# A gated cross-attention block on Trainium2: Q and K projections from float32r halves, denominators copied out of the shared bank, and a new plan of the small pieces

## The chip, the cores and the metric

The kernel runs on one core of one Trainium2 chip. Its time is device microseconds from start to end of one execution; the median of three runs before the change is 1440.33 us (1439.82 to 1441.51). The trace comes from one profiled execution.

## The reference, cut to what matters

x has 2048 tokens of 256 features, the context 1601 tokens of 256. There are 16 heads of 64, and a feed-forward part of 768 with simulated quantisation.

```python
q = layernorm(x)
Q = einsum('bsm,hmd->bhsd', q, Wq)
K = einsum('bsm,hmd->bhsd', ctx, Wk)
V = einsum('bsm,hmd->bhsd', ctx, Wv)
A = softmax(einsum('bhsd,bhtd->bhst', Q, K) / sqrt(64), axis=-1)
x = x + tanh(g_xattn) * (concat_heads(A @ V) @ Wo)

h = act_qdq(layernorm(x))                    # act_qdq: 16-bit grid, scale from the tensor's largest value
up, gate = act_qdq(h @ dq(w_up).T), act_qdq(h @ dq(w_gate).T)   # dq: 4-bit blocks of 32
o = act_qdq(act_qdq(gate * fixed16(sigmoid(gate))) * up)
out = x + tanh(g_ffn) * (o @ dq(w_down).T)
```

## The kernel before, in words

The order of the work is written out by hand for each engine; semaphores tie the engines together. There is a prologue (transposing context and normalised x, K and Q of the first pair, the first row maxima), then eight windows, one for each pair of heads, and then the feed-forward part. Windows 1 to 6 are three turns of a loop of two.

A window (`window`) has 52 steps. The queries come in four chunks of 512, the keys in 13 tiles of up to 128, and a step `i` is one key tile `t = i % 13` of one chunk `c = i // 13`. For each step TensorE computes scores of both heads (`scores`, three float32r products from halves, a fourth for the shift of the maxima in the first two tiles of a chunk), ScalarE takes the exponential into a ring of four (`exp`, L545), TensorE multiplies the values into bank `ob` (`values`), and GpSimd adds the exponentials of a chunk up in SBUF, `psum_p` (`add`, L444 and L448), for the denominators.

Exponentials need a row maximum first. `unit_scores` gives maxima a chunk ahead: a unit is two matmuls into the one pair of banks `mb`, and VectorE's reduction of it (`unit_max`, L665) frees `mb` for the next unit. 16 units make a chunk; `TWO_UNITS` says how many units go with each pair of steps. The loop body handles two steps, and TensorE's order in it is: first unit, scores of both steps, second unit, the desk piece of the even step, third unit, values of two steps, a fourth unit, the desk piece of the odd step.

A desk piece is a small job that goes through one PSUM bank, `desk`, one after the other. `PREP_AT` and `D_AT`, `OA_AT`, `OB_AT`, `T_AT` give the step of each:

- K0 to K3, Q0 to Q3, V0 to V3 prepare the next pair: a projection, then ScalarE and VectorE split the result into halves.
- D0 to D3 sum the denominators over the partitions. Then VectorE normalises (L711 to L724) in four quarters of 128 columns: a reciprocal in the bank (L717), then the copied output `o_sb` times it (L720).
- Oa and Ob of each chunk multiply with `w_o` and VectorE adds to `xacc` (L701). T1 to T3 and T0 turn the negated maxima into a row, which ScalarE copies and a DMA of SyncE spreads. A prime is a piece of the chunk 3 of the pair before.
- W0 to W7 turn the feed-forward weights in the last window, where VectorE also quantises them (`quantise_weights`, L726) and takes statistics of the second layernorm.

TensorE waits before each desk piece until the one before it has left the bank (`desk_free`). VectorE does in each two-step: the first maximum, the desk piece held over from the odd step before, then further maxima, the desk piece of the even step, and in between quarters, two in a two-step:

```python
normalise(p * CHUNKS + (c - 1), q, p, "D3'" if c == 0 else f"D{c - 1}")
```

K and Q projections are two float32 products for each piece (L1024 to L1028), from `ctxT` and `xnT`.

Of the kernel before, what the change touches and what calls it, by code (L numbers as in the profile page):

```python
# [13 lines left out]
S = 2048  # L14
# [32 lines left out]
ACT_TURNED = [0, 2, 4, 6, 8]  # L47
DVE_TURNED = [n for n in range(N_TURNED) if n not in ACT_TURNED]
# [4 lines left out]
TURNED_AT = [36, 37, 38, 39, 48, 49, 50, 51]  # L53
LAYERNORM_AT = [36, 37, 40, 44, 48, 50]
# [22 lines left out]
FIRST.update({D_AT[0]: "Q2+", OA_AT[0]: "Q3+"})  # L77
# [5 lines left out]
TWO_UNITS = [3, 2, 2, 4, 3, 2, 2, 2, 2, 3, 3, 2, 2]  # L83
# [35 lines left out]
def quarters_at(d, first=False):  # L119

    return [(c, q) for c in range(1 if first else 0, CHUNKS) for q in range(4)
            if TT * (c // 2) + D_AT[c % 2] // 2 + q // 2 == d]
# [5 lines left out]
def gated_block(nc, x, ctx, g_xattn, g_ffn, wq, wk, wv, wo, w_gate, w_up, w_down, out):  # L128
    whole = ExitStack()
    with whole:  # L130
# [53 lines left out]
        xnT = sb("xnT", [P, KT, S])  # L184
        ctxT = sb("ctxT", [P, KT, TE])
        pair_buffers(1)
# [3 lines left out]
        o_sb = sb("o_sb", [P, 2, CHUNK])  # L190
        shift = sb("shift", [P, 2, CHUNK], F32R)
        shift_one = sb("shift_one", [P, P], F32R)
        w_qkv = [sb(f"w_{n}", [P, KT, P]) for n in "qkv"]
        w_o = sb("w_o", [P, M])
# [62 lines left out]
        turned = sem("turned")  # L257
        took_act, took_dve = sem("took_act"), sem("took_dve")
# [49 lines left out]
        def turned_to(n):  # L308

            kt, c = (n // 4, n % 4) if n < 8 else (n % 2, n % 8 // 2)  # L310
            dst = ctxT if n < 8 else xnT if n < 16 else xq_hi
# [30 lines left out]
        def _(sp):  # L342
# [21 lines left out]
            def window(p, b, first=False, last=False):  # L364
# [9 lines left out]
                else:  # L374
# [3 lines left out]
                    sp.dma_start(w_nat[:, FT:2 * FT, :], w_up.rearrange("(j p) m -> p j m", p=P)).then_inc(wf_in[1], 16)  # L378
                if not first:
# [3 lines left out]
                for c in range(1, CHUNKS):  # L383
                    send_shift(p, c)
# [29 lines left out]
        def _(pool):  # L414
# [38 lines left out]

            window(0)
# [17 lines left out]
        def _(act):  # L472
# [7 lines left out]
            def desk_piece(p, name, b):  # L480
# [25 lines left out]
                if k == "V":  # L506
# [15 lines left out]

            act.wait_ge(consts, 1)
# [3 lines left out]
            for name in PROLOGUE:  # L527
                if name == "K2":
# [5 lines left out]
                if name == "Q0":  # L534
                    take_turned(8, *turned_to(8))
                desk_piece(-1, name, 0)

# [20 lines left out]
            def window(p, b, first=False, last=False):  # L558
                order = desk_order(first, last)
                for d in range(STEPS // 2):  # L560
# [5 lines left out]
                    if 2 * d in order:  # L566
                        desk_piece(p, order[2 * d], 1 - b)
                    if (2 * d + 1) % TT == 0:
# [70 lines left out]
        def _(dve):  # L639
# [70 lines left out]

            def normalise(done, q, p, name):  # L711
# [11 lines left out]
                elif isinstance(p, int) and p == PAIRS:  # L723
# [36 lines left out]

            for n in range(1, 8, 2):
                take_turned(n, *turned_to(n))
            layernorm_stats(range(TOK), 0)
            for name in ("K0", "K1"):
                desk_piece(-1, name, 0)
            dve.wait_ge(sd_ready, 1)
            nc.vector.reciprocal(rs[:, :], sd[:, :]).then_inc(rs_ready, 1)
            dve.wait_ge(rs_ready, 1)
            for j in range(TOK):
                nc.vector.tensor_scalar(xn[:, j, :], xacc[:, j, :], mv[:, j, 0:1], rs[:, j:j + 1],  # L770
                                        ALU.subtract, ALU.mult).then_inc(xn_ready, 1)
                if j == 7:
                    take_turned(9, *turned_to(9))
# [3 lines left out]
            for n in range(10, 14):  # L777
                take_turned(n, *turned_to(n))
            desk_piece(-1, "Q0", 0)
            for n in range(14, 16):  # L780
                take_turned(n, *turned_to(n))
# [8 lines left out]
            def window(p, b, first=False, last=False):  # L790
                order = desk_order(first, last)
                held = None
                for d in range(STEPS // 2):
                    units, quarters = units_of_two(d, last), quarters_at(d, first)

                    def normalise_one():
                        if quarters:
                            c, q = quarters.pop(0)
                            normalise(p * CHUNKS + (c - 1), q, p, "D3'" if c == 0 else f"D{c - 1}")

                    second = quarters and quarters[0][1] > 0
# [4 lines left out]
                    if second:  # L806
                        normalise_one()
# [7 lines left out]
                    if not second:  # L815
                        normalise_one()
# [7 lines left out]
                if last:  # L824
                    desk_piece(*held)
# [141 lines left out]
        def _(pe):  # L967
# [4 lines left out]
            def copied_out(n):  # L972

                if n in ACT_TURNED:
                    pe.wait_ge(took_act, ACT_TURNED.index(n) + 1)
                else:
                    pe.wait_ge(took_dve, DVE_TURNED.index(n) + 1)
# [13 lines left out]
            def desk_piece(p, name, b):  # L991
# [5 lines left out]
                if k in "QKV":  # L997
                    q, _ = prepared(p, name, b)
                    if n == 0:

                        pe.wait_ge({"Q": wq_in, "K": wk_in, "V": wv_in}[k], q * 32 + 32)
# [3 lines left out]
                if k == "D":  # L1005
                    done = p * STEPS + (0 if name.endswith("'") else TT * (n + 1))
                    pe.wait_ge(added, done)
                if k == "O":
                    n = int(name[2])
                    if not name.endswith("'"):  # L1010
                        pe.wait_ge(wo_in, p * 16 + 16)
                if k == "T":
# [11 lines left out]
                if k in "QK":  # L1024
                    src, w = (xnT, w_qkv[0]) if k == "Q" else (ctxT, w_qkv[1])
                    c0, cols = (n * CHUNK, CHUNK) if k == "Q" else k_cols(n)
                    for kt in range(KT):
                        last = mm(bank[:, 0:cols], w[:, kt, :], src[:, kt, c0:c0 + cols], kt == 0, kt == KT - 1)  # L1028
# [226 lines left out]
```

## Time and profile before

| | |
|---|---|
| median of three runs | 1440.33 us |
| profiled execution | 1437.77 us |
| its span | 1436.0 us |
| mean granted TensorE clock | 0.962 of full |
| TensorE matmul busy | 1297.6 us (90%) |
| VectorE busy | 963.1 us (67%) |
| ScalarE busy | 596.7 us (42%) |
| GpSimd busy | 930.9 us (65%) |
| DMA, mean over the span | 10 GB/s |

A span is from the first to the last instruction. A matmul's duration in a timeline includes its way through the array, so the spacing of starts says what it costs, and durations add up to more than the time. PE is TensorE, PEld its weight loads, DVE is VectorE, ACT ScalarE, POOL GpSimd, SP SyncE. Almost every matmul has line L970, a helper, so groups are told apart by tile.

The windows run from about 58 to 1234 us, the feed-forward part to the end. Matmuls of float32 are shown as two instructions for each product.

### The profile page before, as it was taken

To read this page: it belongs to the slowest core of one execution; us is meant where nothing else is said; L and a number is where in the kernel's file an instruction comes from. 1 tells how busy PE (TensorE), PEld (TensorE's weight loads), DVE (VectorE), ACT (ScalarE), POOL (GpSimd) and SP (SyncE) were. 2 spreads that over 40 slices of the span, in tenths; PEclk is the share of its full clock that TensorE was granted. 3 is DMA by queue.
4 is the path that set the end of the run, shared out by engine and by line. 5 is a ranking of instruction groups with operands and counts; after the bars stand their busy time and mean duration, and the time that the engine had idled before them with its cause. 6 is when DMAs were issued, how large, how long until landed. Compare 5 with 4: busy or idle time off the path is not lost.

```text
span 1436.0 us, 20122 instructions
## 1 busy us (share of the span) xinstructions
PE 1297.6 (90%) x7026; PEld 686.4 (48%) x7026; DVE 963.1 (67%) x1278; ACT 596.7 (42%) x717; POOL 930.9 (65%) x407
## 2 busy tenths in 40 slices
PE   5899999999999999999999999999998789599238
PEld 3444444444445445444444545454544334277127
DVE  6766667666766566666666676666767885658982
ACT  3244444444444344444444344444343334247730
POOL 0177787778787777788778777887787787301100
PEclk8999999999999999999999999999999999799669
DMA  4000000000000000000000000000001000000001
GB/s 119 8 4 1 1 12 5 1 1 11 6 2 1 3 15 1 1 1 16 1 1 1 17 1 1 1 16 1 1 1 48 1 1 1 22 0 1 0 0 59
DMA packets 24434, 13.86 MB, mean 10 GB/s; under 512 B 13962, under 2 KB 24076, under 8 KB 24332
## 3 DMA queue, kind: packets, MB, share of 16 engines
q1 hardware_dynamic: 24332, 12.53, 3.2%
q8 instruction: 61, 1.00, 0.3%
q14 instruction: 41, 0.34, 0.1%
HBM read 10.29 MB, written 2.10 MB: 9 GB/s over the span
## 4 chain that ended last, share of the span: by engine, by line
PE 63%; DVE 29%; issue 3%; ACT 2%; POOL 1%; DMA 0%; DVEq 0%; SPq 0%; POOLq 0%
PE scores L970 19%; PE desk L970 17%; PE ob L970 15%; DVE mx L665 11%; PE mb L970 11%; DVE desk L717 8%; DVE lanes L844 1%; POOL psum_p L448 1%; DVE o_sb L720 1%; DVE xacc L701 1%; DVE gate L942 1%; ACT up L624 1%; PE scores L987 1%; DVE gate L915 1%; DVE st L645 1%
## 5 line engine op out<-in xcount | busy, mean ns | idle before, releaser
L448 POOL TENSOR_TENSOR psum_p<-psum_p,ring 128x1024 f32<-128x1024 f32 (+1 forms) x352 | 837.1, 2378 | 168.4 <-ACT ring L545 131.7
L665 DVE TENSOR_REDUCE mx<-mb 128x2 f32<-128x800 f32 x499 | 495.6, 993 | 295.6 <-PE mb L970 295.5
L545 ACT ACTIVATE ring<-scores 128x1024 f32<-128x1024 f32 (+1 forms) x416 | 403.8, 1022 | 398.8 <-PE scores L970 398.8
L970 PE MATMUL ob<-ring,v_pair 128*64 128x512 f32 (+1 forms) x1664 | 405.8, 607 | 0.2 <-ACT o_sb L556 0.2
L970 PE MATMUL mb<-k_hi,q_hi 64*128 64x400 f32 x998 | 214.2, 425 | 39.8 <-DVE mx L665 25.5
L970 PEld LDWEIGHTS mb<-k_hi,q_hi 64*128 64x128 f32 x998 | 93.8, 184 | 265.5 <-DVE mx L665 159.6
L970 PEld LDWEIGHTS ob<-ring,v_pair 128*64 128x64 f32 (+1 forms) x1664 | 103.3, 136 | 193.5 <-issue 141.7
L444 POOL TENSOR_TENSOR psum_p<-ring 128x1024 f32<-128x1024 f32 x32 | 75.5, 2360 | 149.2 <-ACT ring L545 136.6
L970 PE MATMUL scores<-q_hi,d_hi 64*128 64x512 f32 (+1 forms) x832 | 167.0, 397 | 0.0
L970 PE MATMUL scores<-q_hi,d_lo 64*128 64x512 f32 (+1 forms) x832 | 166.1, 394 | 0.0
L970 PE MATMUL scores<-q_lo,d_hi 64*128 64x512 f32 (+1 forms) x832 | 166.1, 394 | 0.0
L717 DVE RECIPROCAL desk<-desk 128x128 f32<-128x128 f32 x128 | 122.8, 959 | 8.4 <-PE desk L970 7.8
L970 PEld LDWEIGHTS scores<-q_hi,d_lo 64*128 64x128 f32 (+1 forms) x832 | 77.9, 182 | 19.8
L970 PEld LDWEIGHTS scores<-q_hi,d_hi 64*128 64x128 f32 (+1 forms) x832 | 77.8, 183 | 14.3 <-issue 2.9
L970 PEld LDWEIGHTS scores<-q_lo,d_hi 64*128 64x128 f32 (+1 forms) x832 | 77.8, 183 | 10.6
L970 PE MATMUL desk<-w_o,o_sb 128*128 128x256 f32 x248 | 70.1, 405 | 0.4 <-DVE o_sb L720 0.4
L970 PE MATMUL desk<-xnT,w_q 128*128 128x512 f32 x124 | 63.3, 634 | 0.8 <-issue 0.8
L970 PE MATMUL scores<-xq_hi,w_hl 128*128 128x512 f32 x192 | 61.6, 402 | 2.0 <-DVE xq_lo L901 2.0
L468 POOL TENSOR_SCALAR ring<-ring 128x2048 int32<-128x2048 f32 x6 | 13.3, 2211 | 72.8 <-ACT ring L620 72.8
L510 ACT ACTIVATE v_pair<-desk 128x512 f32<-128x512 f32 x23 | 13.8, 599 | 110.4 <-PE desk L970 110.4
L844 DVE TENSOR_REDUCE lanes<-gate 128x1 f32<-128x2048 f32 x18 | 41.1, 2286 | 18.3 <-ACT gate L596 17.9
L970 PE MATMUL desk<-w_v,ctxT 128*128 128x128 f32 (+1 forms) x400 | 52.4, 282 | 0.0
(166 smaller groups left out, 1049.7 us busy)
## 6 DMA issues: line engine op xcount, KB each, us to landing
xacc<-in_x SPq DMA_DIRECT2D x4, 512.0 KB, 6.5
out<-xacc SPq DMA_DIRECT2D x4, 512.0 KB, 2.9
v_pair<-in_ctx SPq DMA_DIRECT2D x2, 768.0 KB
w_k<-in_L_xattn_Wk SPq DMA_DIRECT2D x16, 64.0 KB, 2.1
w_q<-in_L_xattn_Wq SPq DMA_DIRECT2D x16, 64.0 KB, 2.0
w_v<-in_L_xattn_Wv SPq DMA_DIRECT2D x16, 64.0 KB, 2.1
w_o<-in_L_xattn_Wo SPq DMA_DIRECT2D x8, 128.0 KB, 2.1
shift<-nmT SPq DMA_DIRECT2D x64, 2.0 KB
```

The lines of the kernel that those rows point to most:

```text
L444: nc.gpsimd.tensor_tensor(acc, ring[:, (i - 1) % RING, :], ring[:, i % RING, :], ALU.add).then_inc(added, 2)
L448: nc.gpsimd.tensor_tensor(acc, acc, ring[0:rows, i % RING, :], ALU.add).then_inc(added, 1)
L545: nc.scalar.activation(ring[0:rows, i % RING, :], sc[i % 2][0:rows, :], ACT.Exp, scale=SCALE)\
L624: nc.scalar.activation(up[:, it, :], up[:, it, :], ACT.Copy, bias=ROUND, scale=scb[:, UP, 1:2]).then_inc(u_rnd, 1)
L645: nc.vector.bn_stats(st[:, j, :], xacc[:, j, :]).then_inc(ln_stats, 1)
L665: nc.vector.tensor_reduce(mx[:, :, j, u], bank[:, :, 0:MPIECES[u][1]], AX.X, ALU.max)\
L701: nc.vector.scalar_tensor_tensor(out=dst, in0=bank.rearrange("p (a m) -> p a m", m=M), scalar=tg[:, 0:1], in1=dst, op0=ALU.mult, op1=ALU.add)\
L717: nc.vector.reciprocal(desk[:, cols], desk[:, cols]).then_inc(den_inv, 1)
L720: op = nc.vector.tensor_tensor(o, o, desk[:, cols], ALU.mult)
L844: nc.vector.tensor_reduce(lanes[:, n, it:it + 1], src, AX.X, ALU.max, apply_absolute_value=True).then_inc(lane_max, 1)
L915: nc.vector.scalar_tensor_tensor(out=gate[:, it, :], in0=int_s[it % 2], scalar=SIG - 1, in1=int_a[it % 2], op0=ALU.min, op1=ALU.mult).then ...
L970: return nc.tensor.matmul(out_, lhsT, rhs, start=start, stop=stop, skip_group_check=onto)
```

## The change

1. **Q from halves.** The normalised x is kept as `xn_hi` and `xn_lo` in place of `xnT`. In the prologue ScalarE copies all eight turned pieces out (float32r) and VectorE subtracts to make `xn_lo`. The weights are split for each pair: `q_weights_high` on ScalarE behind step 21, `q_weights_low` on VectorE behind step 25. A Q piece is six float32r products, three for each half of the features.
2. **K from halves, from pair 1 on.** GpSimd splits the context once, before its first addition; `k_weights_high` and `k_weights_low` split the weights behind steps 5 and 7.
3. **Denominators.** ScalarE copies the D piece out of the bank into `rden` in SBUF and frees the bank. VectorE's `scale_values` inverts a quarter of `rden` and multiplies `o_sb` by it, one quarter in each of four two-steps: quarter 0 behind the even desk piece, quarters 1 to 3 between the first and the second maximum. O pieces wait for a new semaphore, `o_scaled`. The last D3' behind the windows stays as it was.
4. **Plan.** O pieces come later (steps 16, 18 and 22, 24 of a cycle of 26 in place of 6, 8 and 18, 20), V0 to V2 earlier, K and Q to other steps; `TWO_UNITS`, `TURNED_AT` and `LAYERNORM_AT` are new. SyncE sends the first shift of a window ahead of the load of `w_o`.

```diff
-TURNED_AT = [36, 37, 38, 39, 48, 49, 50, 51]
-LAYERNORM_AT = [36, 37, 40, 44, 48, 50]
+TURNED_AT = [26, 30, 32, 34, 36, 38, 46, 47]
+LAYERNORM_AT = [36, 37, 45, 46, 50, 51]
-D_AT, OA_AT, OB_AT, T_AT = (2, 14), (6, 18), (8, 20), (9, 21)
-PREP_AT = {0: "V3+", 7: "V0", 10: "K0", 12: "K1", 19: "V1", 22: "K2", 24: "K3",
-           26: "Q0", 33: "V2", 36: "Q1", 38: "Q2", 48: "Q3"}
+D_AT, OA_AT, OB_AT, T_AT = (2, 14), (16, 22), (18, 24), (9, 21)
+PREP_AT = {0: "V3+", 4: "V0", 6: "V1", 8: "V2", 10: "K0", 12: "K1",
+           26: "K2", 30: "K3", 32: "Q0", 36: "Q1", 38: "Q2", 46: "Q3"}
+WQ_HIGH_AT, WQ_LOW_AT = 10, 12
+WK_HIGH_AT, WK_LOW_AT = 2, 3
-FIRST.update({D_AT[0]: "Q2+", OA_AT[0]: "Q3+"})
+FIRST.update({2: "Q2+", 4: "Q3+", 6: "V0", 8: "V1", OA_AT[0]: "V2"})
-TWO_UNITS = [3, 2, 2, 4, 3, 2, 2, 2, 2, 3, 3, 2, 2]
+TWO_UNITS = [2, 3, 3, 2, 2, 2, 2, 3, 3, 2, 2, 3, 3]
+def chunk_ended(d, first, ahead):
+    for c in range(1 if first else 0, CHUNKS):
+        if TT * (c // 2) + D_AT[c % 2] // 2 + ahead == d:
+            return c
+    return None
@@ gpsimd, ahead of window(0)
+            for kt in range(KT):
+                nc.gpsimd.tensor_copy(ctx_hi[:, kt, :], ctxT[:, kt, :]).then_inc(ctx_high, 1)
+            for kt in range(KT):
+                pool.wait_ge(ctx_high, kt + 1)
+                nc.gpsimd.tensor_tensor(ctx_lo[:, kt, :], ctxT[:, kt, :], ctx_hi[:, kt, :].bitcast(F32),
+                                        ALU.subtract).then_inc(ctx_split, 1)
@@ scalar, desk_piece
+                if k == "D":
+                    chunk = 0 if name.endswith("'") else int(name[1]) + 1
+                    act.wait_ge(desk_full, desk_before(p, name) + 1)
+                    if not (isinstance(p, int) and p == 0 and chunk == 1):
+                        act.wait_ge(o_scaled, p * CHUNKS + (chunk - 1))
+                    nc.scalar.activation(rden[:, :], desk[:, :], ACT.Copy).then_inc(desk_free, 1)
@@ vector
+            def scale_values(p, c, q):
+                cols, done = slice(q * P, (q + 1) * P), p * CHUNKS + (c - 1)
+                o = o_sb[:, (c - 1) % 2, cols]
+                if q == 0:
+                    dve.wait_ge(desk_free, desk_before(p, "D3'" if c == 0 else f"D{c - 1}") + 1)
+                    dve.wait_ge(o_copied, done + 1)
+                nc.vector.reciprocal(rden[:, cols], rden[:, cols]).then_inc(den_inv, 1)
+                dve.wait_ge(den_inv, done * 4 + (q + 1))
+                op = nc.vector.tensor_tensor(o, o, rden[:, cols], ALU.mult)
+                if q == 3:
+                    op.then_inc(o_scaled, 1)
...
+                    units = units_of_two(d, last)
                     for chunk, n in units[:1]:
                         unit_max(p * CHUNKS + chunk, n, False)
                     if held:
                         desk_piece(*held)
-                    if second:
-                        normalise_one()
+                    for q in (1, 2, 3):
+                        c = chunk_ended(d, first, q)
+                        if c is not None:
+                            scale_values(p, c, q)
                     for chunk, n in units[1:3]:
                         unit_max(p * CHUNKS + chunk, n, False)
                     if 2 * d in order:
                         desk_piece(p, order[2 * d], 1 - b)
-                    normalise_one()
+                    c = chunk_ended(d, first, 0)
+                    if c is not None:
+                        scale_values(p, c, 0)
@@ tensor, desk_piece
+                if k == "Q":
+                    cols = slice(n * CHUNK, (n + 1) * CHUNK)
+                    terms = [(w, x_, kt) for kt in range(KT)
+                             for w, x_ in ((wq_hi, xn_hi), (wq_lo, xn_hi), (wq_hi, xn_lo))]
+                    for m, (w, x_, kt) in enumerate(terms):
+                        last = mm(bank[:, :], w[:, kt, :], x_[:, kt, cols], m == 0, m == len(terms) - 1)
+                if k == "K" and not (isinstance(p, int) and p == -1):
+                    c0, cols = k_cols(n)
+                    terms = [(w, x_, kt) for kt in range(KT)
+                             for w, x_ in ((wk_hi, ctx_hi), (wk_lo, ctx_hi), (wk_hi, ctx_lo))]
+                    for m, (w, x_, kt) in enumerate(terms):
+                        last = mm(bank[:, 0:cols], w[:, kt, :], x_[:, kt, c0:c0 + cols], m == 0, m == len(terms) - 1)
```

## Rows read from the trace of the kernel before

**Rows 1.** Windows: stretch and length, busy us PE, PEld, DVE, ACT, POOL; clock, DMA
```profile
100.00:1090.00 990.00, 972.37 (x5433) 482.78 (x5431) 655.94 (x842) 423.01 (x517) 769.95 (x326) 1.00 0.02 6
1090.00:1236.00 146.00, 120.94 (x661) 55.50 (x657) 104.89 (x150) 55.22 (x65) 114.29 (x47) 0.96 0.01 2
```

**Rows 2.** Waits of PE, 100 to 1090 us: total us, times, longest
```profile
PE mb L970 <- DVE mx L665: 3.8, 9, 0.5
```

**Rows 3.** Timeline of PE around a K piece: start, us, instruction
```profile
380.50 1.98 PE L970 MATMUL desk<-ctxT,w_k 128*128 128x512 f32 x4
382.42 1.94 PE L970 MATMUL ob<-ring,v_pair 128*64 128x512 f32 x8
```

**Rows 4.** Timeline in the feed-forward products, a turn of three matmuls apart
```profile
1268.26 0.40 PE L970 MATMUL scores<-xq_lo,w_hl 128*128 128x512 f32 x1
...
1268.95 0.40 PE L970 MATMUL scores<-xq_lo,w_hl 128*128 128x512 f32 x1
```

**Rows 5.** Timeline of PE behind a D0 piece
```profile
541.16 0.45 PE L970 MATMUL mb<-k_hi,q_hi 64*128 64x402 f32 x2
541.53 1.08 PE L970 MATMUL desk<-psum_p,ones 128*64 128x512 f32 x4
542.44 1.89 PE L970 MATMUL ob<-ring,v_pair 128*64 128x512 f32 x8
544.26 0.45 PE L970 MATMUL mb<-k_hi,q_hi 64*128 64x400 f32 x2
...
546.10 0.45 PE L970 MATMUL mb<-k_hi,q_hi 64*128 64x400 f32 x2
...
548.35 0.45 PE L970 MATMUL mb<-k_hi,q_hi 64*128 64x402 f32 x2
...
550.30 0.45 PE L970 MATMUL mb<-k_hi,q_hi 64*128 64x402 f32 x2
...
551.84 0.45 PE L970 MATMUL mb<-k_hi,q_hi 64*128 64x400 f32 x2
```

**Rows 6.** Timeline of DVE in the same stretch
```profile
542.66 0.97 DVE L717 RECIPROCAL desk<-desk 128x128 f32<-128x128 f32 x1
543.66 0.29 DVE L720 TENSOR_TENSOR o_sb<-o_sb,desk 128x128 f32<-128x128 f32 x1
543.87 0.96 DVE L717 RECIPROCAL desk<-desk 128x128 f32<-128x128 f32 x1
...
545.06 0.98 DVE L665 TENSOR_REDUCE mx<-mb 128x2 f32<-128x800 f32 x1
545.97 0.96 DVE L717 RECIPROCAL desk<-desk 128x128 f32<-128x128 f32 x1
```

**Rows 7.** Timeline of POOL in the same stretch
```profile
544.36 9.93 POOL L448 TENSOR_TENSOR psum_p<-psum_p,ring 128x1024 f32<-128x1024 f32 x4
```

**Rows 8.** Groups by line: busy us, mean ns of one; idle before, releaser
```profile
L720 DVE TENSOR_TENSOR o_sb<-o_sb,desk 128x128 f32<-128x128 f32 x128 | 36.9, 288 | 4.4
...
L744 DVE TENSOR_TENSOR w_nat<-w_nat,winv 128x768 f32<-128x768 f32 x4 | 7.1, 1764 | 0.0
L747 DVE TENSOR_SCALAR w_nat<-w_nat 128x768 f32<-128x768 f32 x4 | 7.0, 1758 | 0.0
L749 DVE TENSOR_TENSOR w_nat<-w_nat,wsc 128x768 f32<-128x768 f32 x4 | 7.0, 1738 | 0.0
...
L744 DVE TENSOR_TENSOR wd_nat<-wd_nat,winv 128x768 f32<-128x768 f32 x2 | 1.8, 950 | 0.0
L749 DVE TENSOR_TENSOR wd_nat<-wd_nat,wsc 128x768 f32<-128x768 f32 x2 | 1.8, 948 | 0.0
...
L747 DVE TENSOR_SCALAR wd_nat<-wd_nat 128x768 f32<-128x768 f32 x2 | 1.0, 551 | 0.0
...
L448 POOL TENSOR_TENSOR psum_p<-psum_p,ring 128x1024 f32<-128x1024 f32 (+1 forms) x352 | 837.1, 2378 | 168.4 <-ACT ring L545 131.7 <-POOL psum_p L448 0.4
```

**Rows 9.** Timeline of PE at the end of the last window
```profile
1234.02 1.97 PE L970 MATMUL desk<-psum_p,ones 128*64 128x512 f32 x4 [4.54 <-POOL psum_p L448]
```

More of the change, by code:

```diff
@@ L46 @@
 N_TURNED = 24
-ACT_TURNED = [0, 2, 4, 6, 8]
-DVE_TURNED = [n for n in range(N_TURNED) if n not in ACT_TURNED]
 N_WT = 8
@@ L382, in window @@
                     sp.dma_start(w_o[:, :], wo_v[p]).then_inc(wo_in, 16)
-                for c in range(1, CHUNKS):
+                for c in range(2, CHUNKS):
                     send_shift(p, c)
@@ L534, in _ @@
                 if name == "Q0":
-                    take_turned(8, *turned_to(8))
+                    for n in (8, 9):
+                        take_turned(n, *turned_to(n))
                 desk_piece(-1, name, 0)
+                if name == "Q0":
+                    for n in range(10, 16):
+                        take_turned(n, *turned_to(n))
             def exp(p, i):
@@ L567, in window @@
                         desk_piece(p, order[2 * d], 1 - b)
+                    if d == WK_HIGH_AT and not last:
+                        k_weights_high(p + 1)
+                    if d == WQ_HIGH_AT and not last:
+                        q_weights_high(p + 1)
                     if (2 * d + 1) % TT == 0:
@@ L722, in normalise @@
                     op.then_inc(desk_free, 1)
-                elif isinstance(p, int) and p == PAIRS:
+                else:
                     op.then_inc(o_norm, 1)
@@ L772, in _ @@
                 if j == 7:
-                    take_turned(9, *turned_to(9))
+                    lower_half(8)
+                    lower_half(9)
             for name in ("K2", "K3"):
                 desk_piece(-1, name, 0)
-            for n in range(10, 14):
-                take_turned(n, *turned_to(n))
+            for n in range(10, 12):
+                lower_half(n)
             desk_piece(-1, "Q0", 0)
-            for n in range(14, 16):
-                take_turned(n, *turned_to(n))
+            for n in range(12, 16):
+                lower_half(n)
             for n in range(UNITS):
@@ L793, in window @@
                 for d in range(STEPS // 2):
[L794 to L801, printed above, removed]
+                    units = units_of_two(d, last)
                     for chunk, n in units[:1]:
@@ L811, in window @@
                         desk_piece(p, order[2 * d], 1 - b)
-                    normalise_one()
+                    c = chunk_ended(d, first, 0)
+                    if c is not None:
+                        scale_values(p, c, 0)
                     for chunk, n in units[3:]:
                         unit_max(p * CHUNKS + chunk, n, False)
-                    if not second:
-                        normalise_one()
+                    if d == WK_LOW_AT and not last:
+                        k_weights_low(p + 1)
+                    if d == WQ_LOW_AT and not last:
+                        q_weights_low(p + 1)
                     held = (p, order[2 * d + 1], 1 - b) if 2 * d + 1 in order else None
@@ L972, in copied_out @@
             def copied_out(n):
[L974 to L975 removed]
+                if n < 8 and n % 2 == 0:
+                    pe.wait_ge(took_act, n // 2 + 1)
                 else:
[L977 removed]
+                    pe.wait_ge(took_dve, n // 2 + 1 if n < 8 else n - 3)
             def turn(n):
@@ L999, in desk_piece @@
                     if n == 0:
-                        pe.wait_ge({"Q": wq_in, "K": wk_in, "V": wv_in}[k], q * 32 + 32)
+                        if k == "Q":
+                            pe.wait_ge(wq_low, q + 1)
+                        elif k == "K" and not (isinstance(p, int) and p == -1):
+                            pe.wait_ge(wk_low, q)
+                            pe.wait_ge(ctx_split, KT)
+                        else:
+                            pe.wait_ge({"K": wk_in, "V": wv_in}[k], q * 32 + 32)
                 if k == "W":
```

64 lines of the change are left out of this document (50 added, 14 removed).

## The prediction, made before the changed kernel ran

> **What bounds the kernel now.** I read the table by stage first [rows 1]. Between 100 and 1090 us TensorE is busy for 972 of 990 us at granted clock 1.00, while VectorE has 656, GpSimd 770 and ScalarE 423. Nearly all of the windows of the first seven pairs of heads run there, so in that stage TensorE's order of work is the time. The list of TensorE's waits there [rows 2] adds that VectorE made it wait 3.8 us in all, in nine places of half a microsecond. Two things follow. Matmul time that goes is gained in full, and VectorE, a third idle, can be late by some tenths of a microsecond for nothing, but not by much more: there is one bank for the row maxima (`mb`), so each unit of scores waits until VectorE has reduced the unit before it. The rest of the reading is how near that coupling is to its edge: timelines of one K piece, and of one stretch behind a denominator piece on three engines.
>
> **Projections from halves.** A Q or K piece is now two float32 products of 512 columns: it starts at 380.50 and the value matmuls behind it at 382.42, so 1.92 us [rows 3]. The new form is six float32r matmuls with 128 rows and 512 columns, which the feed-forward stage already has: three of them take 1268.26 to 1268.95, 0.23 each [rows 4], so 1.39 us for six. That saves 0.53 us a piece. Pieces that run in the bound stage: 4 Q for each of the pairs 1 to 7 and Q2, Q3 of pair 0, which is 30; K0 to K2 of the pairs 1 to 7, which is 21. K3 has 66 columns and counts as nothing. 51 x 0.53 = 27.0 us less; bounds 23 to 28 if a tenth is lost around a piece or nothing is.
>
> What the halves add is covered: on ScalarE two copies of weights and four of denominators in each window of 52 steps stand behind exponentials on an engine that is busy 43% of the stage [rows 1]. On GpSimd four instructions of 1602 columns split the context; at 2.38 us for 1024 columns with two inputs [rows 8] that is at most 15 us, and GpSimd's first addition comes only behind the first exponential. If that cover went, the K pieces of pair 1 would wait, which come some 30 us later still.
>
> **Denominators.** Before, VectorE inverts the denominators in the bank and multiplies out of it: quarters of 1.00 + 0.20 us from start to start (542.66, 543.66, 543.87) [rows 6]. Now ScalarE copies the bank away, the bank is free some 4 us earlier, and VectorE inverts and multiplies in SBUF. No TensorE wait on the bank stood in [rows 2], so that freedom gains nothing by itself. But the product changes its kind: both inputs are in SBUF. Before, one was in PSUM, and 128 products had a mean of 288 ns with GpSimd adding all the while [rows 8]. VectorE's instructions that take more than one stream from SBUF are seen in the trace only in the quantiser: on `w_nat`, while GpSimd adds, they take 1764, 1758 and 1738 ns; of the same shape on `wd_nat`, after GpSimd's additions, 950, 551 and 948 [rows 8]. That is (5260 - 2449) / 3 = 0.94 us of wait per instruction, where one GpSimd addition is 2.38 us and four stand back to back (544.36, 9.93 us) in the stretch where the products will be [rows 7]. I take w = 0.94 us for the wait of each product. Its ends: 0, as the 288 ns row has it, and 1.5 us, where each product falls into the first half of an addition.
>
> What w does to TensorE, worked out for D0 (the piece is at 541.53 [rows 5]). Spacings on VectorE: maximum 0.91, reciprocal 1.00, product 0.20 [rows 6]. On TensorE: unit 0.29, the scores of two steps 6 x 0.23 = 1.40, so the second unit of a two-step is due 1.69 behind the first; where only the maximum stands between, units are 1.54 apart (550.30, 551.84) [rows 5]. In the new plan D0's two-step has three units and quarter 0 behind its third maximum. That maximum starts about 0.4 behind its unit, quarter 0 ends at 0.4 + 0.91 + 1.00 + w + 0.20, and the next two-step begins 0.29 + 1.87 = 2.16 behind the unit: VectorE is 0.33 + w late for it. That one has three units too, and quarter 1 between its first and second maximum. A unit follows the start of the maximum before it by 1.05 (545.06 and 546.10), so the second unit goes at 1.69 or, if later, 1.38 + w. The second maximum starts at 0.33 + w + 0.91 + 1.20 + w, and the third unit goes at 3.5 + 2w. TensorE, which has only Oa3' (half of a K piece, about 1.0) ahead of that unit, would be there at 3.0. Stall: 0.5 us for w = 0, 2.5 for w = 1. The same sum for the others: behind D3' a V piece of 1.9 us covers more (0 and 1.6), behind D1 only K3 stands there (1.2 and 3.2), D2 is as D0. Quarter 3 falls into the two-step in which T2 or T3 closes, and delays the negated maxima that T waits for (0 and 1.5 together). A window: 2.2 us for w = 0, 11.3 for w = 1, so 0.55 + 2.28 w for each D piece; at 0.94 that is 2.7.
>
> Before, the stretch lost little: 546.10 is 0.15 later than 1.69 behind 544.26, and 550.30 is 0.26 later than 1.69 behind 548.35 [rows 5], and about 0.2 where a further unit follows an O piece; 0.7 for each D piece. Windows 0 to 6 have 27 D pieces: 27 x (2.7 - 0.7) = +54 us. The two-steps with three or four units elsewhere lose about 0.2 behind each O piece, in the new plan 1.9 us a window against 2.5: -4 us. Each product also keeps GpSimd off for 0.3 us, 5 us a window of an engine with 22% idle; nothing. The two subtractions for the low halves of the weights, some 0.4 + w each a window, stand at the end of two-steps in which V1 (1.9) or Ob0 (1.0) gives VectorE that time; without it, 2 x 1.3 a window more.
>
> **The last window** gains nothing, as it has no K or Q to prepare. TensorE is busy 121 of 146 us [rows 1]: VectorE's quantiser already holds the units up in its first half. Eight of its 16 products fall there, 8 x 0.94 = 7.5 us on an engine that is the bound most of the time: +6. Its end is GpSimd's, which TensorE waits for by 4.54 us [rows 9], so the later O pieces and earlier weight turns move nothing: 0. Bounds 0 and +12.
>
> **The prologue** is VectorE's. It gets one subtraction of 256 columns (0.42, by 128 columns in 288 ns and 768 in 950 [rows 8]) and eight subtractions for seven copies, about 0.7 more: +1, bounds 0 and +4.
>
> **Sum.** -27 + 54 - 4 + 6 + 1 = +30. The profiled execution took 1437.8 us, so 1467.8; the median of the runs shown is 2.6 above it, so 1470.
>
> The Trainium skill, SBUF — State Buffer, section Who interferes with whom, says that a VectorE instruction with two SBUF inputs and a GpSimd instruction that reads SBUF lock each other out, the later one until the earlier has ended. The pairs of `w_nat` and `wd_nat` agree in kind. By the rule alone, with GpSimd never idle, the wait would be half of an addition, 1.19 us, and the time that of the first rival below.
>
> **Rivals.**
> (1) The wait is longer than the quantiser's mean, since the additions stand back to back behind every D piece [rows 7]: half of 2.38 is 1.19. Then 27 x (0.55 + 2.71 - 0.7) = +69, the last window +8, and the whole -27 + 69 - 4 + 8 + 1 = +47: 1487. For it: 9.93 us for four without a gap. Against: stalls of TensorE delay the exponentials, so GpSimd runs dry and the next quarter finds it idle.
> (2) The other side: the products find the gaps, or one of 128 columns is not held at all. It decides from w below 0.5, where 27 x (2.28 w - 0.15) + 6 w + 1 just eats 27 + 4. At w = 0: -27 - 4 - 4 + 1 = -34, so 1406; at 0.25, about 1423. For it: 288 ns in all 128 cases so far, and quarters that are now spread over four two-steps. Against: that product had one input in PSUM, which is just what goes.
> (3) The halves save nothing, since a change of weights ahead of each of the six matmuls shows: 27 us more, 1497. The spacing of [rows 4] contains such changes, so nothing in the rows speaks for it.
>
> **How the numbers follow.** About 0.2%, 3 us, is what a measurement of this kernel can tell from no change. The forecast and its neighbourhood (w from 0.6 to 1.1) get 0.48, rival 1 gets 0.20, rival 2 gets 0.23, rival 3 gets 0.02, and 0.07 is for w near 0.5, where gain and loss cancel; of that, 0.04 is no change, 0.02 slower and 0.01 faster. Slower 0.48 + 0.20 + 0.02 + 0.02 = 0.72, same 0.04, faster 0.24. The likeliest case by itself reaches from 1447 to 1482. Both signs hold chance, so the range goes from 1413, which leaves the lower part of rival 2 outside, to 1498, above rival 1.
>
> **What would show it.** Right: Q and K pieces of six matmuls in 1.4 us; products of the denominators with a mean near 1.2 us and a maximum above 2 in place of 288 ns; TensorE's waits on the maxima grown from 3.8 us to tens of microseconds, at the third unit of the two-steps behind D0, D1 and D2; windows some 3.5 us longer. Wrong: products of 0.3 us throughout, or TensorE busy without waits between D and the O pieces; then the 27 us are on the table and the time is below 1425. A clock below full in the bound stage would add a loss that stands in no term here.

## The result, and the profile after

The changed kernel takes 1569.17 us (median; 1567.48 to 1571.76), the kernel before 1440.18: a ratio of 1.0895 with a 95% interval of 1.0876 to 1.0915. The forecast was 1470, in a range of 1413 to 1498. The sign came out; the loss is 129 us where 30 were foreseen.

The table by stage, for the stretch that answers to [rows 1] (columns as there; the stage is longer now, and 950 us of it are taken):

```profile
100.00:1050.00 950.00, 836.80 (x4693) 430.78 (x4693) 705.98 (x727) 375.32 (x472) 655.17 (x277) 0.97 0.02 4
```

TensorE is busy for 88% of it, where it was 98%, and its granted clock is 0.97 where it was 1.00. TensorE's waits in the same stretch (total us, times, longest) answer to the 3.8 us of [rows 2]:

```profile
PE mb L1052 <- DVE mx L715: 87.3, 75, 2.9
PE desk L1137 <- DVE nm L719: 12.9, 6, 2.2
PE desk L1137 <- DVE q_lo L731: 6.8, 6, 1.2
```

All three name VectorE. What VectorE does longer is in the groups by line (busy us, mean ns of one, idle before), and below them is what GpSimd does meanwhile:

```profile
L782 DVE TENSOR_TENSOR o_sb<-o_sb,rden 128x128 f32<-128x128 f32 x124 | 208.7, 1683 | 4.3
L780 DVE RECIPROCAL rden<-rden 128x128 f32<-128x128 f32 x124 | 116.5, 940 | 4.4 <-ACT rden L545 4.4
...
L770 DVE TENSOR_TENSOR wq_lo<-w_q,wq_hi 128x256 fp32r<-128x256 f32 x8 | 16.4, 2056 | 0.0
L764 DVE TENSOR_TENSOR wk_lo<-w_k,wk_hi 128x256 fp32r<-128x256 f32 x7 | 11.4, 1626 | 0.0
...
L795 DVE TENSOR_TENSOR o_sb<-o_sb,desk 128x128 f32<-128x128 f32 x4 | 1.1, 287 | 0.1
```

```profile
L463 POOL TENSOR_TENSOR psum_p<-psum_p,ring 128x1024 f32<-128x1024 f32 (+1 forms) x352 | 834.3, 2370 | 293.0 <-ACT ring L591 266.0
```

The product with both inputs in SBUF (L782) has a mean of 1683 ns; the four that still read a bank (L795) take 287, as all 128 did before [rows 8]. The reciprocal, with one input, moved to SBUF too and costs nothing more: 940 ns. The lower clock is a part of what the totals show: the same 7146 matmuls are busy for 1315.3 us here and for 1272.5 in the experiment that takes one input of the product away (below).

Three timelines of one place show how the loss comes about (start us, us, instruction, idle before). VectorE, quarters 0 and 1 behind the piece D1:

```profile
318.80 0.55 DVE L782 TENSOR_TENSOR o_sb<-o_sb,rden 128x128 f32<-128x128 f32 x1
319.27 0.98 DVE L715 TENSOR_REDUCE mx<-mb 128x2 f32<-128x804 f32 x1
320.18 0.94 DVE L780 RECIPROCAL rden<-rden 128x128 f32<-128x128 f32 x1
321.15 2.31 DVE L782 TENSOR_TENSOR o_sb<-o_sb,rden 128x128 f32<-128x128 f32 x1
323.38 0.98 DVE L715 TENSOR_REDUCE mx<-mb 128x2 f32<-128x800 f32 x1
```

GpSimd:

```profile
320.96 4.84 POOL L463 TENSOR_TENSOR psum_p<-psum_p,ring 128x1024 f32<-128x1024 f32 x2 [1.76 <-ACT ring L591]
```

TensorE:

```profile
320.36 0.41 PE L1052 MATMUL mb<-k_hi,q_hi 64*128 64x400 f32 x2
320.69 0.30 PE L1052 MATMUL desk<-ctx_hi,wk_hi 128*128 128x66 f32 x1
...
321.27 0.28 PE L1052 MATMUL desk<-ctx_lo,wk_hi 128*128 128x66 f32 x1
324.41 0.70 PE L1052 MATMUL mb<-k_hi,q_hi 64*128 64x400 f32 x2 [2.86 <-DVE mx L715]
325.04 3.68 PE L1052 MATMUL ob<-ring,v_pair 128*64 128x512 f32 x8
```

GpSimd begins an addition at 320.96, VectorE's product follows at 321.15 and ends at 323.46, when the first of the two additions (2.4 us) is over. The maximum stands behind it, and TensorE, which had only the K3 piece to do, waits for 2.86 us. Then its matmuls themselves are slow: eight value matmuls take 3.68 us, against 1.94 before [rows 3]. The table of stretches behind it, same columns as above:

```profile
324.40:330.40 6.00, 5.99 (x18) 2.54 (x20) 2.59 (x6) 0.00 (x0) 1.40 (x1) 0.50 0.00 0
330.40:340.00 9.60, 8.57 (x49) 4.09 (x45) 7.56 (x9) 4.75 (x6) 7.45 (x4) 1.00 0.01 2
```

The granted clock is 0.50 (1.2 GHz) for 6 us behind the wait and 1.00 (2.4 GHz) again after it. With the product replaced (experiment 1 below), the wait at this place is 0.81 us:

```profile
295.85 0.45 PE L1053 MATMUL mb<-k_hi,q_hi 64*128 64x400 f32 x2 [0.81 <-DVE mx L716]
```

So to hold one product for 2 us costs 2 us of waiting here, and the 6 us at half clock cost about 3 more (an estimate, half of 6).

### The profile page after: what moved, and what is told of

Same layout as the page of the kernel before. It is cut to its first block, busy times and chain, and to the rows that moved or that the text cites. A ratio compares the mean times of both kernels' runs of the same rounds, so it can differ in the third digit from the quotient of the medians.

```text
span 1568.9 us, 20555 instructions
## 1 busy us (share of the span) xinstructions
PE 1315.3 (84%) x7146; PEld 718.5 (46%) x7146; DVE 1149.3 (73%) x1294; ACT 623.4 (40%) x770; POOL 938.7 (60%) x411
## 3 DMA queue, kind: packets, MB, share of 16 engines
q8 instruction: 64, 1.05, 0.3%
## 4 chain that ended last, share of the span: by engine, by line
PE 49%; DVE 29%; issue 16%; ACT 2%; POOL 2%; DMA 1%; SPq 1%; DVEq 0%; ACTq 0%; POOLq 0%
PE ob L1052 15%; PE scores L1052 15%; DVE mx L715 12%; PE mb L1052 9%; PE desk L1052 9%; DVE rden L780 6%; DVE o_sb L782 2%; POOL psum_p L463 2%; DVE lanes L926 1%; DVE xacc L751 1%; DVE gate L1024 1%; ACT up L674 1%; DVE gate L997 1%; DMA xacc<-in_x 0%; DVE d_hi L742 0%
## 5 line engine op out<-in xcount | busy, mean ns | idle before, releaser
L463 POOL TENSOR_TENSOR psum_p<-psum_p,ring 128x1024 f32<-128x1024 f32 (+1 forms) x352 | 834.3, 2370 | 293.0 <-ACT ring L591 266.0
L715 DVE TENSOR_REDUCE mx<-mb 128x2 f32<-128x804 f32 (+1 forms) x498 | 493.1, 990 | 262.5 <-PE mb L1052 262.2
L1052 PE MATMUL ob<-ring,v_pair 128*64 128x512 f32 (+1 forms) x1664 | 424.0, 630 | 1.6 <-ACT ring L591 1.3
L1052 PE MATMUL mb<-k_hi,q_hi 64*128 64x402 f32 (+1 forms) x996 | 217.8, 433 | 132.7 <-DVE mx L715 124.9
L782 DVE TENSOR_TENSOR o_sb<-o_sb,rden 128x128 f32<-128x128 f32 x124 | 208.7, 1683 | 4.3
L1052 PE MATMUL scores<-q_hi,d_hi 64*128 64x512 f32 (+1 forms) x832 | 170.9, 406 | 0.3 <-DMA shift<-nmT 0.3
L1052 PE MATMUL scores<-q_lo,d_hi 64*128 64x512 f32 (+1 forms) x832 | 169.4, 402 | 0.0
L1052 PE MATMUL scores<-q_hi,d_lo 64*128 64x512 f32 (+1 forms) x832 | 169.3, 402 | 0.0
L780 DVE RECIPROCAL rden<-rden 128x128 f32<-128x128 f32 x124 | 116.5, 940 | 4.4 <-ACT rden L545 4.4
L1052 PEld LDWEIGHTS desk<-w_o,o_sb 128*128 128x128 f32 x248 | 42.8, 193 | 19.5 <-issue 16.1
```

The costliest lines, as they stand in the source:

```text
L463: nc.gpsimd.tensor_tensor(acc, acc, ring[0:rows, i % RING, :], ALU.add).then_inc(added, 1)
L715: nc.vector.tensor_reduce(mx[:, :, j, u], bank[:, :, 0:MPIECES[u][1]], AX.X, ALU.max)\
L780: nc.vector.reciprocal(rden[:, cols], rden[:, cols]).then_inc(den_inv, 1)
L782: op = nc.vector.tensor_tensor(o, o, rden[:, cols], ALU.mult)
L1052: return nc.tensor.matmul(out_, lhsT, rhs, start=start, stop=stop, skip_group_check=onto)
```

## The experiments

Theory A: the product, now with two inputs in SBUF, waits until GpSimd's addition ends, and nothing else of the change costs. Rivals: the plan or the desk pieces cost; the product is slow of itself; GpSimd's own load.

**1. One input.** In place of the product stands an instruction of the same length (294 ns) that reads one quarter of `o_sb` alone; the scaling is left out.

```diff
-                op = nc.vector.tensor_tensor(o, o, rden[:, cols], ALU.mult)
+                op = nc.vector.bn_stats(spare[:, q, :], o)
```

> The changed kernel, but in place of the product o_sb x rden stands an instruction of about the same length that reads one quarter of o_sb alone (statistics into a spare tile); the scaling is left out. Theory A (the product is held until GpSimd's running addition ends, because both its inputs are in SBUF): the stand-in takes about 0.3 us each time in place of 1.68, TensorE's waits on the maxima fall from 125 to below 50 us, and the time to 1415 to 1435 (1440 less 51 pieces at 0.31 us, a few us either way for the new plan). Theory B (VectorE has too much in the two-steps behind D whatever the product waits for: three units and a quarter): the stand-in is short too, but the time stays above 1500. Theory C (the lower granted clock, 0.97 in the stage, carries a third of the loss by itself): about 1470.

1416.01 us (1414.43 to 1418.62), 0.9847 of before [0.983, 0.9863]. Its waits over the whole span:

```profile
PE mb L1053 <- DVE mx L716: 38.9, 46, 2.1
```

and in the changed kernel, also over the whole span:

```profile
PE mb L1052 <- DVE mx L715: 124.9, 105, 3.5
...
PE desk L1137 <- DVE nm L719: 16.3, 8, 2.2
PE desk L1137 <- DVE q_lo L731: 7.9, 7, 1.2
```

The waits for `nm` and `q_lo` are gone and those for the maxima are 86.0 us less: 110.2 together. TensorE's busy time is 42.8 us less. That is 153.0 of the 154.7 us between the two spans. A stands for the partner: without the two-input product the change loses no time. Not all of the 153 us is the product's own wait, though; some 10 us come behind VectorE's other held instructions (below).

**2. Additions of 16 columns.** The other partner: GpSimd's instructions stay, and are short; the other 1008 columns of the sums are left out.

```diff
...
-                    nc.gpsimd.tensor_tensor(acc, acc, ring[0:rows, i % RING, :], ALU.add).then_inc(added, 1)
+                    nc.gpsimd.tensor_tensor(acc[:, 0:16], acc[:, 0:16], ring[0:rows, i % RING, 0:16], ALU.add).then_inc(added, 1)
```

> The additions of GpSimd take 16 of the 1024 columns (the other columns of the sums are left out, and the accumulators are filled once at the start); every instruction and semaphore stays. Theory A (GpSimd's additions hold the product): the product takes 0.3 us, and the time is that of the stand-in or less, 1395 to 1425. Rival B (the product is slow of itself, by its two inputs in SBUF, its place in place or its semaphore, whatever GpSimd does): it stays near 1.7 us, and the time near 1569.

1401.57 us (1399.96 to 1403.44), 0.9744 of before [0.9727, 0.9762], with the product as the change has it:

```profile
L783 DVE TENSOR_TENSOR o_sb<-o_sb,rden 128x128 f32<-128x128 f32 x124 | 36.2, 292 | 4.2
```

Neither two inputs in SBUF nor the place nor the semaphore makes the product slow: it takes 292 ns when GpSimd is short. The 14 us below experiment 1 are made in the last window (125.0 us from its D3' piece to its end, against 138.9), where the quantiser's instructions are no longer held either. Windows 0 to 6 take the same in both, 1010.1 and 1010.4 us.

**3. Additions in two halves.** Each addition is two of 512 columns, one behind the other.

```diff
+                for h, s in enumerate(halves):
...
-                    nc.gpsimd.tensor_tensor(acc, acc, ring[0:rows, i % RING, :], ALU.add).then_inc(added, 1)
+                        op = nc.gpsimd.tensor_tensor(acc[:, s], acc[:, s], ring[0:rows, i % RING, s], ALU.add)
...
```

> Every addition of GpSimd is cut into two of 512 columns; the rest is the changed kernel. Theory A (a product waits for the end of the one addition that is under way): the wait falls to about half, from a mean of 1.39 us to 0.7, and with it half of the 153 us between the stand-in (1416) and the changed kernel (1569): 1490, 1470 to 1515. Rival B (the hold is not given up between two additions that follow each other at once): the product's mean stays at 1.6 us or more, and the time at 1569 or above. Rival C (the wait is no matter of the additions): 1569.

1476.41 us (1469.58 to 1478.6), 1.027 of before [1.025, 1.029]. The groups of VectorE's product and of GpSimd's addition:

```profile
L790 DVE TENSOR_TENSOR o_sb<-o_sb,rden 128x128 f32<-128x128 f32 x124 | 116.8, 942 | 4.2
...
L466 POOL TENSOR_TENSOR psum_p<-psum_p,ring 128x512 f32<-128x512 f32 (+1 forms) x704 | 904.8, 1285 | 163.6 <-ACT ring L599 94.4
```

The product's wait falls from 1.39 to 0.65 us (942 less 292) as the addition falls from 2.37 to 1.29. No product lasts above 1.44 us. So it is the end of the one addition under way that frees it, even where the next follows some 0.1 us behind. GpSimd's busy time grows by 76 us for it; TensorE waits for its sums for 13.5 us, where it was 4.4.

**4. Quarters 1 to 3 behind the maxima of their two-step.**

```diff
-                    for q in (1, 2, 3):
-                        c = chunk_ended(d, first, q)
...
                     for chunk, n in units[3:]:
                         unit_max(p * CHUNKS + chunk, n, False)
+                    for q in (1, 2, 3):
+                        c = chunk_ended(d, first, q)
...
```

> The changed kernel with quarters 1 to 3 moved behind all maxima of their two-step; nothing else. If the loss is made where a quarter stands ahead of the second maximum, so that the second or third unit of the same two-step waits (the prediction's working), those waits go and about half of the loss with them: 1490 to 1520, with products that still wait 1.0 to 1.5 us. If a held product costs TensorE its wait wherever it stands (VectorE's lateness is passed on to the next first unit), 1550 to 1570.

1485.23 us (1483.17 to 1487.02), 1.033 of before [1.0312, 1.0347]: 84 us less than the changed kernel, and 5 us below the range that was expected.

```profile
L782 DVE TENSOR_TENSOR o_sb<-o_sb,rden 128x128 f32<-128x128 f32 x124 | 128.1, 1033 | 4.2
```

The wait is shorter at the new place (1033 ns for 1683), and the longest wait of TensorE from 100 to 1050 us is 1.4 us where it was 2.9. The table for that stretch:

```profile
100.00:1050.00 950.00, 882.00 (x5074) 454.51 (x5071) 690.55 (x784) 405.38 (x511) 708.13 (x299) 1.00 0.02 5
```

The clock is back at 1.00.

**5. Only quarters 2 and 3 behind the maxima.** The same edit, with quarter 1 left in its place.

> Quarters 2 and 3 of a chunk's scaling stand behind all maxima of their two-step; quarter 1 stays where the change has it. With all three behind, the time was 1485, 84 us less than the changed kernel. If each of the three quarters stalls TensorE alike (theory A): two thirds of the 84 us, 1513, 1500 to 1530. If only quarter 1 stalls it, as the prediction counted: 1565. If quarter 1 doesn't: 1485.

1547.38 us (1545.33 to 1550.65), 1.0766 of before [1.0746, 1.0786]: 22 us less than the changed kernel. None of the three expectations fits; it lies between the first two. The product's mean falls to 1251 ns, but TensorE still waits for 2.9 us at the longest and the stage has a clock of 0.97:

```profile
100.00:1050.00 950.00, 862.44 (x4844) 442.66 (x4843) 666.20 (x747) 385.92 (x485) 675.87 (x285) 0.97 0.02 4
```

So to move quarter 1 as well is worth the other 62 of the 84 us of experiment 4, and about 28 of these are clock (0.03 of 950 us).

**6. One quarter of the sixteen.** Only quarter 1 behind D1, the place of the timelines above, goes behind the maxima.

```diff
-                        if c is not None:
+                        if c is not None and (c, q) != (2, 1):
                             scale_values(p, c, q)
...
+                    if chunk_ended(d, first, 1) == 2:
+                        scale_values(p, 2, 1)
```

> Of the 124 products, one in each window is moved: quarter 1 behind the D1 piece, where TensorE has only the K3 piece (66 columns) to do, goes behind the maxima of its two-step. In the changed kernel TensorE waits 2.86 us there (324.41), and its granted clock is 0.50 for the 6 us that follow. Theory A (the fall of the clock comes of that wait): without it some 2 us of waiting go and 3 us of work at half clock, in seven windows: 35 us less, 1534, 1525 to 1545, and TensorE's busy time falls from 1315 to some 1295. Rival B (the clock falls whatever this wait is, or the next product stalls in its place): only the wait, 7 x 2 us at most, 1555 to 1569, with TensorE's busy time as it was.

1546.64 us (1536.78 to 1549.32), 1.0738 of before [1.0692, 1.0785]: 22.5 us less, between the two theories. The waits, whole span:

```profile
PE mb L1054 <- DVE mx L715: 111.0, 109, 3.4
PE desk L1139 <- DVE nm L719: 16.3, 8, 2.2
```

13.9 us of waiting for the maxima are gone, 2 for each of seven windows, as both theories had it. TensorE's busy time is 1307.7, 7.6 less and not 20. The clock of the stretch from 100 to 1050 us is 0.98. At the seven places the wait is now 0.30 us and the clock stays at 1.00, but it falls at other waits instead, such as this one of a T piece (below it the stretch behind it):

```profile
448.26 0.27 PE L1139 MATMUL desk<-ident,nm 128*8 128x128 f32 x1 [2.16 <-DVE nm L719]
```

```profile
449.30:452.70 3.40, 3.40 (x15) 2.42 (x12) 1.64 (x2) 2.05 (x2) 1.81 (x2) 0.50 0.01 1
```

**7. The halves alone.** The kernel before with Q and K pieces from halves; its denominators and its plan of pieces stay.

> The kernel before with the Q and K projections from halves alone: old plan, normalising in the bank. By the changed kernel's pieces (1.60 us each, not 1.39) 51 x 0.31 = 16 us less: 1424, a little more for the prologue (+3). By the prediction's 0.53 a piece: 1413. If the two weight subtractions of VectorE (two SBUF inputs) cost TensorE their waits too (about 1.2 and 1.9 us a window): 1440.

1426.89 us (1422.08 to 1429.07), 0.9925 of before [0.9908, 0.9942]: 12 us gained. TensorE's busy time falls from 1297.6 to 1283.0, and windows 0 to 6 of the profiled execution, from the first scores to the D3' piece of the last window, from 1031.0 to 1016.3.

**8. Denominators and plan alone.** The changed kernel with Q and K pieces as two float32 products, the low half of the normalised x left out.

> The changed kernel with Q and K pieces as two float32 products again (from the high half of x; the low half is left out); denominators, splits of the weights and plan as changed. If TensorE's time still counts between the stalls: 1569 + 16 = 1585. If VectorE and GpSimd set the stage now: within 5 us of 1569, and then the halves bring nothing in this kernel.

1588.91 us (1585.48 to 1591.26), 1.1047 of before [1.1025, 1.1069]: +150. The halves give 20 us to the changed kernel, although TensorE waits so much there.

**9. The products on GpSimd.** The additions and the products then run one behind the other on one engine; VectorE keeps the reciprocals, the last of the four a two-step earlier. Nothing is left out.

```diff
+            def multiply(p, c):
+                done = p * CHUNKS + (c - 1)
+                pool.wait_ge(den_inv, done * 4 + 4)
+                pool.wait_ge(o_copied, done + 1)
+                o = o_sb[:, (c - 1) % 2, :]
+                nc.gpsimd.tensor_tensor(o, o, rden[:, :], ALU.mult).then_inc(o_scaled, 1)
...
-                dve.wait_ge(den_inv, done * 4 + (q + 1))
-                op = nc.vector.tensor_tensor(o, o, rden[:, cols], ALU.mult)
...
```

> GpSimd makes the product of a chunk, whole (128x512), between its additions; VectorE keeps the four reciprocals, the last one a two-step earlier than the product had its place. Nothing of the computation is left out. Theory A (the product on VectorE, with two inputs in SBUF, is held until GpSimd's addition ends; nothing else of the change costs): as the stand-in with one input, 1416 us, 1405 to 1430; TensorE's waits for maxima fall from 124.9 to about 39 us. Rival B (GpSimd is too full: 75% busy in a window where the product is no burden, and each whole product adds some 1.2 us, half of an addition): the denominators or the ring come late, TensorE waits for the output pieces or the exponentials, over 1440.

1409.58 us (1408.53 to 1411.93), 0.9804 of before [0.9787, 0.9822]. This is the change's whole computation, and it beats both kernels. GpSimd pays:

```profile
L471 POOL TENSOR_TENSOR o_sb<-o_sb,rden 128x512 f32<-128x512 f32 x31 | 39.8, 1283 | 0.0
```

39.8 us on an engine that is busy for 979.1 of 1407.2. TensorE waits for the maxima for 29.4 us over the span, less than the 38.9 of experiment 1.

**10. The two subtractions of the weights on GpSimd too.** As experiment 9, with `wk_lo` and `wq_lo` moved.

> As the kernel with the products on GpSimd (1409.6), and the two subtractions for the low halves of the weights in each window go to GpSimd too; nothing is left out. On VectorE they took 1336 and 878 ns in the mean against some 415 without GpSimd's additions. Theory A (every microsecond for which VectorE is held reaches TensorE): some 7 to 13 us for 15 subtractions, 1397 to 1404. Rival B (they stand where a V piece covers them): 1406 to 1412. Rival C (GpSimd, 70% busy over the span, is delayed by them, or they come too late for the projections): above 1412.

1409.53 us (1408.7 to 1410.77), 0.98 of before [0.9774, 0.9825]: no gain. Theory A in its strong form, that every held microsecond reaches TensorE, falls: in experiment 9 these two are held as well (878 and 1336 ns, against 417 and 415 in experiment 2), and TensorE has no wait behind them in the windows. V1 and Ob0 stand in front of them and give VectorE the time, as the prediction had it.

## Why the prediction was wrong

What was right. The mechanism: the product takes its second input from SBUF and meets GpSimd's additions. The Trainium skill, SBUF — State Buffer, section Who interferes with whom, has it that of such a pair the one that starts later is blocked until the other has finished. Experiments 2 and 3 agree: 292 ns with short additions, 942 with additions of 1.29 us, 1683 with 2.37. The stall behind D1 has about the size that the sum gave it: 0.81 us in experiment 1 and 2.86 in the changed kernel, for 1.2 at w = 0 and 3.2 at w = 1. The freed desk bank and the new plan gain little by themselves: by experiments 1 and 7, 1416.0 against 1426.9, 11 us less; 6 of them lie in windows 0 to 6, for which the terms at w = 0 gave 27 x 0.15 + 4 = 8. The prologue reaches its first scores 3.5 us later (58.7 to 62.2), inside its bounds of 0 to 4.

What was luck. The last window grew by 5.5 us between its D3' piece and its end (144.3 to 149.8), with +6 forecast. But in experiment 1 it takes 138.9: the held products cost 11 us there, where the sum had 6, and the rest of the change gives back 5, where the sum had nothing.

What was wrong is the size of the two main terms, and two that the sum put at nothing: the clock, and the held subtractions of the weights.

**Projections: 27 us forecast, 12 measured.** The spacing of 0.23 holds inside a piece but not at its edges. The first, second and last matmul of a K piece in the changed kernel, and what follows:

```profile
593.24 0.50 PE L1052 MATMUL desk<-ctx_hi,wk_hi 128*128 128x512 f32 x1
593.58 0.40 PE L1052 MATMUL desk<-ctx_hi,wk_lo 128*128 128x512 f32 x1
...
594.51 0.39 PE L1052 MATMUL desk<-ctx_lo,wk_hi 128*128 128x512 f32 x1
594.83 1.51 PE L1052 MATMUL ob<-ring,v_pair 128*64 128x512 f32 x6
```

0.34 and 0.32 us at the edges, four times 0.23 between: 1.59 in place of 1.39, so 0.33 saved a piece against 1.92 [rows 3]. 51 of these are 17 us; alone they brought 12 (15 in windows 0 to 6 of the profiled execution), with the rest of the change 20. The bound "a tenth is lost around a piece" was half of it.

**Denominators: +54 and -4 in windows 0 to 6, and +6 in the last, so +56 forecast; +150 in experiment 8.** Four things:

First, w. It is 1.39 us (1683 less 292 ns), not 0.94, and it is not one number. Sorted by quarter, the 124 rows of the timeline have means of 1.50, 1.31, 1.86 and 2.07 us. The 0.94 came from the quantiser's instructions, whose meetings with GpSimd are others. A product stands in a fixed place of a two-step behind TensorE's matmuls, and so does an addition, so they meet in the same way in each window. For instance, an addition starts just ahead of a product of quarter 2:

```profile
574.88 4.89 POOL L463 TENSOR_TENSOR psum_p<-psum_p,ring 128x1024 f32<-128x1024 f32 x2 [3.14 <-ACT ring L591]
```

```profile
574.98 2.42 DVE L782 TENSOR_TENSOR o_sb<-o_sb,rden 128x128 f32<-128x128 f32 x1
```

The timeline bears this out: at each of the sixteen places of a cycle of four D pieces the products of windows 0 to 6 last the same to within 0.2 us (one of 108 excepted), from 0.29 us at one place to about 2.4 at seven. Rival 1 had the wait of a chance meeting, half of an addition, and was too low for the same reason.

Second, the quarters. The sum worked out the stall behind quarters 0 and 1 and had for quarters 2 and 3 only one term, for T pieces: 7 x 1.5 x 0.94 = 10 us. They are held longest. The waits of the T pieces (those for `nm` and `q_lo`) came to 24 us, to move these two quarters alone gave 22 (experiment 5), and behind the maxima they still stall. So what is passed on to TensorE was too low. The table takes windows 0 to 6 of the profiled executions: 1156.8 us in the changed kernel, 1010.4 in experiment 1. "Held" is VectorE's time in the 108 products there, less 0.292 us each. "Longer" is the time above the 1010.4. "Clock" is TensorE's busy time in each microsecond times the missing part of its clock, added up, above the 2.4 us of experiment 1. The last column is the rest, for each held microsecond.

| kernel | held, us | longer, us | of that clock, us | rest per held us |
|---|---|---|---|---|
| changed | 157.0 | 146.4 | 31.3 | 0.73 |
| one quarter moved (6) | 145.8 | 125.0 | 23.0 | 0.70 |
| two quarters moved (5) | 103.1 | 118.1 | 32.5 | 0.83 |
| three quarters moved (4) | 82.4 | 65.9 | none | 0.80 |
| short additions (3) | 72.6 | 46.7 | 14.5 | 0.44 |

The sum had 27 x 2.28 = 62 us for each microsecond of w, with 27 x 4 products, so 0.57 for each microsecond that a product is held. With whole additions it is 0.70 to 0.83.

Third, the clock, of which the prediction said that it stands in no term: 31 us in windows 0 to 6. Behind the first scores it falls to 0.50 fourteen times there: at each of the seven waits of 2.9 us behind D1, at five of the seven waits of 2.1 us for `nm`, and twice where two waits of 1.05 to 1.35 us follow each other. In experiment 6 the seven falls behind D1 are gone, but it falls at all seven waits for `nm` and at five such pairs; so only 8 of the 31 us came back.

Fourth, the subtractions `wk_lo` and `wq_lo`, which the sum put at nothing because V1 and Ob0 give VectorE the time. With w at 0.94 they would last about 1.36 us; in windows 0 to 6 of the changed kernel they last 1.6 to 1.7 and 2.3, and behind 13 of the 14 TensorE waits for 0.75 us, 10 us together (ahead of `wk_lo` a held product has its share in that):

```profile
304.79 2.29 DVE L770 TENSOR_TENSOR wq_lo<-w_q,wq_hi 128x256 fp32r<-128x256 f32 x1
307.00 0.98 DVE L715 TENSOR_REDUCE mx<-mb 128x2 f32<-128x804 f32 x1
```

```profile
308.04 0.45 PE L1052 MATMUL mb<-k_hi,q_hi 64*128 64x402 f32 x2 [0.76 <-DVE mx L715]
```

In experiment 1, where most of them last 1.2 and 0.5 us, it waits behind one of them, for 0.42 us.

How far these add up, for windows 0 to 6: the sum had 27 x 2.28 x 0.94 = 58 us for the held products, and 146 were measured. Of the 88 between them 31 are clock and 10 the waits behind the subtractions. The products were held for 157 us in place of 108 x 0.94 = 102, which at the sum's own 0.57 is 32 more. Some 15 are left for quarters 2 and 3 and whatever else the 0.57 lacks. The 31 and the 10 are read from the traces; the last two figures are an estimate, since to move a quarter changes the wait of the others too. What makes the clock fall at one wait and not at one like it stays open: in experiment 3 it falls at nine of twenty waits of 1.25 to 1.28 us, and in experiment 4 at none of 51 waits of 1.0 to 1.4.

The reading that would have helped stood in the groups of [rows 8] and in [rows 2]: one bank for the maxima means that whatever VectorE has in front of a maximum is on TensorE's path, in each two-step. The prediction said so, and then summed only the places where a piece was known to be short.

## What to carry to other kernels

When an operand moves from PSUM to SBUF, ask whether the instruction then has two inputs there while GpSimd adds. Here a product of 0.29 us became 1.68, and in front of TensorE's only bank for the maxima 0.7 to 0.8 of each held microsecond reached TensorE, with the loss of clock on top. Price it with the partner's whole instruction, not half of it, where a fixed order lets both start together; and put both on one engine if that has room: 40 us more on GpSimd took 160 us off the changed kernel and made it 28 us faster than the one before.

## What the runs showed of the hardware

TensorE's granted clock fell to 0.50 for 6 us behind a wait of 2.86 us in the middle of a stage that is otherwise at 1.00. It fell at shorter waits too: at five of seven of 2.1 us in the changed kernel, at all seven in experiment 6, and at nine of twenty of 1.25 to 1.28 us in experiment 3. With no wait for VectorE above 1.4 us from 100 to 1050 us (experiment 4) the clock there was 1.00. So the length of a single wait did not decide it, and to take the longest waits away moved a part of the falls to others. In windows 0 to 6 of the changed kernel the falls cost 31 us of 1157, by the table above.

An addition on GpSimd cut into two halves (1285 ns each for 2370) lets a held instruction of VectorE go on between them, with only some 0.1 us from one half to the next. It made the changed kernel 93 us faster for 76 us of GpSimd's time.
